# Two blocks of retention and feed-forward on 8 cores: other shapes for the first retention's products, the second's by pairs of heads, another order of steps

### Which function is being tuned?

```python
# first retention (after rotary embedding of q, k; D is the decay mask, lower triangular)
scores = jnp.einsum('bhsd,bhtd->bhst', Q, K) * D[None]
Y = jnp.einsum('bhst,bhtv->bhsv', scores, V)
# ... group norm of Y by head, gate, output weights

# second retention, by chunks of the sequence, state S carried between them
attn = jnp.einsum('bhid,bhjd->bhij', qb, kb) * mask
o_intra = jnp.einsum('bhij,bhjv->bhiv', attn, vb)
o_inter = jnp.einsum('bhid,bhdv->bhiv', qb * cross_dec[:, :, None], S)
S_new = gC[:, None, None] * S + jnp.einsum('bhjd,bhjv->bhdv', kb * k_dec[:, :, None], vb)
```

### What was edited?

The padded `va` goes: values are kept in `vv`. In block A the states are made by 64x64 tiles (four heads at once), and copied with a 0/1 column (`gm`) that keeps the two pairs' own parts; `carry` and `attend` compute the products with the queries masked for even and odd heads (`qm`) side by side, twice as many columns in each, and two new steps select the own half of each result: `y0`, `y1` on ScalarE and `sel0`, `sel1` on VectorE. `carry` and `attend` of both blocks are split in two halves, each behind its own mask. The states of both blocks lie in other halves of their banks. At the start, the weights' quantisation is computed without the moments of lane 0 between its steps, and the sum with the bias is on GpSimd ahead of the centring on ScalarE. There are 7 warming products, not 12. `ORDER` is new for every engine, with lane 0 ahead in it.

```diff
-WARM = (4, 2, 4, 2)
+WARM = (6, 1)
...
-    "tensor": ("ffn0A1 ffn0A0 ffn1A0 ffn1A1 turn0A0 turn1A0 kq0A0 turn0A1 vg0A0 turn1A1 kq0A1 vg0A1 kq1A1 vg1A1 "
-               "kqturn0A1 kq1A0 kqturn1A1 kqturn0A0 statesA1 vg1A0 scoresA1 kqturn1A0 statesA0 carryA1 scoresA0 "
-               "attendA1 yturn0A1 yturn1A1 carryA0 attendA0 yturn0A0 gturn0A1 yturn1A0 gturn1A1 wo0A1 wo1A1 "
-               "xturn0A1 xturn1A1 fin0A1 fin1A1 mturn0A1 gturn0A0 mturn1A1 rrow0A1 wo0A0 gturn1A0 up0A1 up1A1 "
...
+    "tensor": ("ffn0A0 ffn1A0 ffn0A1 ffn1A1 turn0A0 turn1A0 kq0A0 vg0A0 turn0A1 kq1A0 vg1A0 kqturn0A0 kq0A1 "
+               "kqturn1A0 statesA0 vg0A1 turn1A1 scoresA0 kq1A1 kqturn0A1 carry0A0 attend0A0 carry1A0 attend1A0 "
+               "vg1A1 kqturn1A1 yturn0A0 yturn1A0 statesA1 scoresA1 gturn0A0 gturn1A0 wo0A0 wo1A0 carry0A1 "
+               "xturn0A0 xturn1A0 attend0A1 fin0A0 fin1A0 carry1A1 mturn0A0 mturn1A0 attend1A1 rrow0A0 rrow1A0 "
...
-    "vector": ("valueA2 varA2 x10A0 x11A0 x10A1 x11A1 rot0A0 rot0A1 rot1A1 gate0A1 gate1A1 gate0A0 rot1A0 gate1A0 "
...
+    "vector": ("varA2 x10A0 x11A0 valueA2 x10A1 rot0A0 rot1A0 gate0A0 gate1A0 x11A1 rot0A1 mask0A0 mask1A0 rot1A1 "
+               "gate0A1 sel0A0 sel1A0 gate1A1 heads0A0 heads1A0 t20A0 rootsA0 t21A0 norm0A0 norm1A0 mask0A1 x20A0 "
...
             def states_a(b):
                 for c in range(NT):
                     for e in range(2):
-                        for g in range(G):
-                            rows = slice(32 * g, 32 * g + 32)
-                            v = va[b][keys_of(e), c, 2 * g:2 * g + 2, :]
-                            v = bass.AP(v.tensor, v.offset, [v.ap[0], [48, 2], [1, E0]])
-                            mm = nc.tensor.matmul(bank(b, 2 + e, c * 2 * E0, 2 * E0)[rows].rearrange("p (e n) -> p e n", e=2),
-                                                  kqr[b][keys_of(e), c // 2, c % 2, 0, rows], v, start=True, stop=True,
-                                                  skip_group_check=True)
+                        for g in range(2):
+                            rows = slice(64 * g, 64 * g + 64)
+                            mm = nc.tensor.matmul(bank(b, 2 + e, BANK // 2 + c * HC, HC)[rows],
+                                                  kqr[b][keys_of(e), c // 2, c % 2, 0, rows], vv[b][keys_of(e), c, rows],
+                                                  start=True, stop=True, skip_group_check=True)
                 mm.then_inc(s["state", b], 1)
...
+            def queries_of(b, rows, i):
+                c, e = i // 2, i % 2
+                first = (c % 2) * P + e * HC
+                return qm[b][rows, c // 2, :, first:first + HC]
+
+            def scores_a(b):
                 for c in range(NT):
                     for e in range(2):
                         for g in range(G):
                             rows = slice(32 * g, 32 * g + 32)
-                            if blk == A:
-                                at = bank(b, g, c * P, P)[keys_of(e)].rearrange("p (e n) -> p e n", e=2)
-                                first = (c % 2) * P + e * HC
-                                queries = qm[b][rows, c // 2, :, first:first + HC]
-                            else:
-                                at, queries = bank(b, g, c * HC, HC)[keys_of(e)], kt_at(b, rows, 2 * c + e, 1)
-                            mm = nc.tensor.matmul(at, kt_at(b, rows, 2 * c + e), queries, start=(c == 0), stop=True,
-                                                  skip_group_check=True)
+                            at = bank(b, g, c * P, P)[keys_of(e)].rearrange("p (e n) -> p e n", e=2)
+                            mm = nc.tensor.matmul(at, kt_at(b, rows, 2 * c + e), queries_of(b, rows, 2 * c + e), start=(c == 0),
+                                                  stop=True, skip_group_check=True)
                 mm.then_inc(s["sc", b], 1)
 
-            def carry_a(b):
+            def scores_b(b):
+                for c in range(NT):
+                    for e in range(2):
+                        for hd in range(H1):
+                            rows = slice(K1 * hd, K1 * (hd + 1))
+                            mm = nc.tensor.matmul(bank(b, hd, c * HC, HC)[keys_of(e)], kt_at(b, rows, 2 * c + e),
+                                                  kt_at(b, rows, 2 * c + e, 1), start=(c == 0), stop=True, skip_group_check=True)
+                mm.then_inc(s["sc", b], 1)
+
+            def y_of(b, rows, c, e):
+                return bank(b, e)[rows].rearrange("p (h c n) -> p h c n", h=2, c=NT)[:, :, c]
+
+            def carry_a(b, half):
+                rows = slice(64 * half, 64 * half + 64)
                 for i in range(1, NH):
-                    for g in range(G):
-                        rows = slice(32 * g, 32 * g + 32)
-                        mm = nc.tensor.matmul(bank(b, i % 2, i // 2 * HC, HC)[rows], um[b][rows, i - 1, 0:2 * E0],
-                                              kt_at(b, rows, i, 1), start=(i <= 2), stop=False, skip_group_check=True)
-                mm.then_inc(s["carry", b], 1)
-
-            def attend_a(b):
+                    nc.tensor.matmul(y_of(b, rows, i // 2, i % 2), um[b][rows, i - 1, :], queries_of(b, rows, i),
+                                     start=(i <= 2), stop=False, skip_group_check=True)
+
+            def attend_a(b, half):
                 for c in range(NT):
-                    for eh in range(2):
-                        for e in range(2):
-                            for g in range(G):
-                                at = ((g * NT + c) * 2 + eh) * HC
-                                mm = nc.tensor.matmul(bank(b, e, c * HC, HC)[32 * g:32 * g + 32],
-                                                      va[b][keys_of(e), c, 2 * g + eh, :], sc[b][keys_of(e), at:at + HC],
-                                                      start=False, stop=(eh == 1), skip_group_check=True)
+                    for e in range(2):
+                        for g in (2 * half, 2 * half + 1):
+                            rows = slice(32 * g, 32 * g + 32)
+                            at = (g * NT + c) * P
+                            mm = nc.tensor.matmul(y_of(b, rows, c, e), vv[b][keys_of(e), c, rows],
+                                                  sc[b][keys_of(e), at:at + P].rearrange("p (h n) -> p h n", h=2),
+                                                  start=False, stop=True, skip_group_check=True)
                 mm.then_inc(s["y", b], 1)
...
-            def carry_b(b):
+            def carry_b(b, half):
                 for i in range(1, NH):
-                    for hd in range(H1):
+                    for hd in (2 * half, 2 * half + 1):
                         rows = slice(K1 * hd, K1 * (hd + 1))
-                        mm = nc.tensor.matmul(y_at(b, hd, i // 2, i % 2), kt_at(b, rows, i, 1), um[b][rows, i - 1, :],
-                                              start=(i <= 2), stop=False, skip_group_check=True)
-                mm.then_inc(s["carry", b], 1)
-
-            def attend_b(b):
+                        nc.tensor.matmul(y_at(b, hd, i // 2, i % 2), kt_at(b, rows, i, 1), um[b][rows, i - 1, :],
+                                         start=(i <= 2), stop=False, skip_group_check=True)
+
+            def attend_b(b, half):
                 for c in range(NT):
-                    for hd in range(H1):
+                    for hd in (2 * half, 2 * half + 1):
                         for e in range(2):
...
-                elif step == "carry":
-                    wait(pe, "msk", b, 2 * n - 1)
-                    hold(step, blk, b, 0, BANK // 2)
-                    wait(pe, "msk", b, 2 * n)
+                    if blk == A:
+                        scores_a(b)
+                    else:
+                        scores_b(b)
+                elif step in ("carry0", "carry1"):
+                    wait(pe, "msk", b, u)
                     wait(pe, "um_sum", b, n)
                     if blk == A:
-                        carry_a(b)
-                    else:
-                        carry_b(b)
-                elif step == "attend":
-                    wait(pe, "carry", b, n)
-                    if blk == A:
-                        attend_a(b)
-                    else:
-                        attend_b(b)
+                        carry_a(b, half)
+                    else:
+                        carry_b(b, half)
+                elif step in ("attend0", "attend1"):
+                    wait(pe, "msk", b, u)
+                    if blk == A:
+                        attend_a(b, half)
+                    else:
+                        attend_b(b, half)
                 elif step in ("yturn0", "yturn1"):
-                    wait(pe, "yt", b, 1)
+                    wait(pe, "yt", b, 2)
...
             def centred(b):
                 wait(act, "var_in", b, 1)
-                for j in range(NT):
```

(173 more changed lines are left out.)

### What does the profiler show before the change?

One profiled execution on the slowest core, in us unless ns is written; L12 is line 12 of the kernel. 1 busy time (PEld: TensorE's weight loads), 2 busy tenths in 40 slices (PEclk: granted clock), 3 DMA queues, 4 the chain that ended last, 5 costly groups with the idle time before them and its releaser, 6 DMA issues.

```text
span 125.8 us, 4209 instructions; the slowest of 8 cores (122.3 to 125.8 us)
## 1 busy us (share of the span) xinstructions
PE 108.6 (86%) x1668; PEld 88.7 (71%) x1668; DVE 81.7 (65%) x260; ACT 75.2 (60%) x254; POOL 47.9 (38%) x97
## 2 busy tenths in 40 slices
PE   5696899986957379499999999999999999999990
PEld 1233678754845277288898888888689889898880
DVE  0157979957077738998359886258974837966641
ACT  4016598996622066389757895365597365589620
POOL 4706587259920005444507005029305518050000
PEclk9999999999599968999999999999999999999999
DMA  5799993000000000000000000000000000000013
GB/s 65 189 339 298 315 311 139 3 5 5 8 5 0 5 0 5 0 0 0 0 5 3 3 0 5 5 0 0 0 5 5 5 0 0 0 5 0 3 42 125
DMA packets 2211, 5.99 MB, mean 48 GB/s; under 512 B 384, under 2 KB 1040, under 8 KB 2192
## 3 DMA queue, kind: packets, MB, share of 16 engines
q1 hardware_dynamic: 2016, 5.70, 15.2%
q10 hardware_dynamic: 176, 0.02, 0.2%
HBM read 5.20 MB, written 0.52 MB: 46 GB/s over the span
## 4 chain that ended last, share of the span: by engine, by line
PE 61%; DVE 13%; DMA 8%; issue 7%; POOL 6%; ACT 2%; SPq 1%; DVEq 0%; POOLq 0%; ACTq 0%
PE ps L553 11%; PE ps L571 10%; PE ps L282 9%; DMA first<-in_first 8%; PE ps L269 5%; PE ps L326 4%; PE ps L365 3%; PE ps L344 3%; POOL grstd L779 3%; PE ps L510 2%; PE ps L451 2%; PE ps L334 2%; DVE work L946 2%; DVE work L1009 2%; PE ps L497 2%
## 5 line engine op out<-in xcount | busy, mean ns | idle before, releaser
L754 ACT ACTIVATE work<-ps,columns 128x256 f32<-128x256 f32 x32 | 14.7, 474 | 8.3 <-PE ps L553 8.0
L553 PE MATMUL ps<-xn,big 128*128 128x256 f32 x64 | 18.9, 392 | 0.0
L282 PE MATMUL ps<-wb,xt 128*128 128x256 f32 x48 | 11.5, 381 | 0.3 <-ACT vv L700 0.3
L553 PEld LDWEIGHTS ps<-xn,big 128*128 128x128 f32 x64 | 10.3, 190 | 1.0 <-issue 0.4
L946 DVE TENSOR_TENSOR work<-ps,small 128x1024 f32<-128x1024 f32 (+1 forms) x8 | 7.3, 953 | 5.3 <-PE ps L326 5.3
L779 POOL TENSOR_TENSOR grstd<-gve,mhalf 128x8 f32<-128x8 f32 x4 | 6.5, 1639 | 9.5 <-DVE gve L1059 9.5
L282 PEld LDWEIGHTS ps<-wb,xt 128*128 128x128 f32 x48 | 8.7, 190 | 1.7 <-ACT vv L700 0.7
L571 PE MATMUL ps<-w_c,work 128*128 128x129 f32 x64 | 8.8, 274 | 0.0
L571 PEld LDWEIGHTS ps<-w_c,work 128*128 128x128 f32 x64 | 8.3, 191 | 0.4
L571 PE MATMUL ps<-big,work 128*128 128x128 f32 x64 | 8.6, 275 | 0.0
L571 PEld LDWEIGHTS ps<-big,work 128*128 128x128 f32 x64 | 8.2, 192 | 0.5
(11 more groups left out here) (215 smaller groups left out, 290.0 us busy)
## 6 DMA issues: line engine op xcount, KB each, us to landing
both<-in_x SPq DMA_DIRECT2D x2, 512.0 KB, 7.0
rot<-in_rotb SPq DMA_DIRECT2D x2, 512.0 KB, 14.0
first<-in_first SPq DMA_DIRECT2D x1, 768.0 KB, 9.5
big<-in_big SPq DMA_DIRECT2D x1, 768.0 KB, 12.6
rot<-in_rota SPq DMA_DIRECT2D x1, 512.0 KB, 10.8
wb<-in_wb SPq DMA_DIRECT2D x1, 512.0 KB, 12.4
out_x<-both SPq DMA_DIRECT2D x4, 128.0 KB, 1.8
small<-in_small SPq DMA_DIRECT2D x1, 320.0 KB, 11.6
```

Source lines behind the costliest of these rows:

```text
L282: mm = nc.tensor.matmul(bank(b, k, j * width, width), src[:, j], w, start=True, stop=True, skip_group_check=True)
L553: nc.tensor.matmul(bank(b, 3 - half % 2, 0, T2), w1_s[:, f, :], xn[b][:, pair(h)].rearrange("p j n -> p (j n)"), start=True, stop=True, sk ...
L754: nc.scalar.activation(hid[b][:, h, f, :], bank(b, 3 - half % 2, 0, T2), ACT.Gelu_apprx_tanh, bias=b1_s[:, f:f + 1]).then_inc(s["act", b], 1)
```

### How long did it take before?

| | before |
|---|---|
| median of 3 runs | 127.67 us (126.77 to 128.28) |
| the profiled execution: its own time | 127.55 us |
| the profiled execution: span of the slowest core | 125.8 us (cores 122.3 to 125.8) |
| TensorE busy | 108.6 us, 86% |
| VectorE busy | 81.7 us, 65% |
| ScalarE busy | 75.2 us, 60% |
| GpSimd busy | 47.9 us, 38% |
| chain that ended last | PE 61%, VectorE 13%, DMA 8%, issue 7%, GpSimd 6%, ScalarE 2% |

### What was expected?

The prediction took TensorE to bound the kernel from 55 us on, with the change acting mostly ahead of that. Its sum was 127.7 - 6 - 1.5 + 3.9 = 124.1; it predicted 124.0 us, range 120.5 to 127.2.

### Did it help?

The edit cost 4.0% of the run time.

| | before | after |
|---|---|---|
| median | 127.84 us (126.76 to 128.35, 6 runs) | 132.73 us (132.04 to 133.42, 6 runs) |
| ratio, 95% interval | | 1.040 (1.034 to 1.046) |
| the profiled execution: its own time, span of its slowest core | 127.55, 125.8 us | 132.04, 130.3 us |
| mean of the eight cores' spans | 124.4 us | 128.3 us |
| TensorE busy, mean of the eight cores | 109.0 us | 114.4 us |

The change makes the kernel 4.0% slower. In the profiled execution of the changed kernel the cores of one die had a lower clock than those of the other, so rows of one core are taken from core 5, on the other die. Means over eight cores are over all of them.

What follows compares the result with a forecast made beforehand.

Steps and rivals of the forecast that it cites:

- the waits between 28 and 55 us would give back 6 of 11.5 us: First block's retention: 8.2 us TensorE idle plus 3.3 us of clock loss; running sequence 0 ahead returns about 6 us.
- the start would give back 1.5 us: Kernel start: VectorE work moved behind the first x1 and GpSimd's padding fills gone, giving back about 1.5 us.
- the carry costs 3.9 us more: Block A's carry: 28 products of about 128 ns, one tile in use; 2.0 us more per sequence, 3.9 for both.
- attend would be about even: Attend's products on TensorE: half as many at twice the width, so about even in time.

### Why was the prediction wrong?

The forecast was 124.0 us (120.5 to 127.2), faster; measured were 132.7 us and a ratio of 1.040. The main cause is two parts of the change together. The carry of block A (the part that the earlier chunks add) became 28 instructions of 64x64 tiles for each sequence, issued to one tile at a time: with nothing changed but their order of issue, so that two tiles work side by side, the kernel takes 0.994 of the time of the kernel before instead of 1.040 (127.5 us). And the load of `columns` (the biases and 0/1 masks) went from first to second place on ScalarE's queue: with that alone put back it takes 1.007 (129.3 us). With both it takes 0.974 (125.0 us). That is near the forecast by luck: in that kernel the carry costs 1.7 us more than before (4.4 against 2.7 us) and not the 3.9 forecast, and TensorE's idle time from 28 to 55 us is 5.1 us still, against 7.5 before.

- **That the waits between 28 and 55 us would give back 6 of 11.5 us. This step failed**, by the most of all. On core 5 the idle time there fell from 8.2 to 5.3 us, and the granted clock's cost stayed about 3.5 us (0.69 over 8 us and 0.90 over 10, against 0.81 over 9 and 0.84 over 10 before). Over the eight cores the idle time fell by 2.4 us (7.5 to 5.1) and the mean granted clock from 0.86 to 0.81 over these 27 us, which costs 1.4 us more of its pace: about 1 us came back in all. The waits were gathered into one hole: with sequence 0 ahead, its chain of head sums, root and norm stands alone, TensorE waits 3.3 us for the gated values, and the second sequence's carry comes after them in the list. In that chain two VectorE operations took 1.09 and 0.87 us where the same took 0.17 and 0.18 before, with GpSimd working at the time (rows below); no run changed this alone.

- **That the start would give back 1.5 us. This step failed**, by the swap of the two loads, a part of the diff that the prediction passed over. With the means of the value weights and the second sequence's moments behind the first x1 (the first residual sum on VectorE), it should start sooner; it started 1.2 us later on average (14.9 against 13.7 us), as `columns` landed up to 6.8 us after its issue. With the two loads in the old order it started at 11.9 us, 1.8 us sooner than before, so without the swap the term would have had its size. For the means of the weights the mechanism was right: in a kernel with the loads in the old order and the paired carry, the old lists, which put them ahead again, move that start from 11.8 to 13.8 us. For the moments it was not: in the new list they are still ahead of x1. Besides, the 16 products of the first linear part take 3.5 us on average against 2.5 before, and 3.2 with the loads in the old order; in the old kernel with the loads swapped they take 2.2. The 5 warming products less are a possible cause that no run tests.

- **That the carry costs 3.9 us more.** The mechanism, one tile in use and no overlap, was right; the size was off. Measured is 5.4 us (2.7 to 8.1 us, mean of the cores). The price of an instruction was good (119 ns against 128 forecast; what the forecast calls a product is an instruction, two of which make a product). The price of the old carry was read from a chain at a low granted clock (0.81 from 28 to 37 us, 0.56 in the row itself): 1.62 us, where it takes 0.98 at full clock. And part of the new carry falls behind the hole, where the clock is low: 14 instructions take 2.33 us on core 5 and 3.24 us on core 6, against 1.74 at full clock.

- **That attend would be about even.** It rose by 1.2 us (3.6 to 4.8), as each half is now issued alone between carries, and on five cores one half falls into the low clock. With its halves adjacent for the first sequence (the kernel with the paired carry) it is back at 3.7.

- **Was the order the cause?** The old lists of steps in the changed kernel gave 2.0 points back (1.020), which looked like it. But with `columns` first and the carry paired they gave nothing (0.979 against 0.974, intervals overlapping). The trace shows where their gain lay: they put the halves of carry and attend side by side (2.89 us for 28 instructions of carry, not 3.4, and 1.56 us for 64 of attend, not 2.2).

The terms overlap, as the low clock behind the hole is in the waits' term and in the carry's. Split without overlap, over the eight cores of the two traces: the mean span rose by 3.9 us (124.4 to 128.3). TensorE's idle time fell by 1.5 us (from 28 to 55 us 7.5 to 5.1, ahead of that 3.7 to 5.5, behind it 4.1 to 3.2), and its busy time rose by 5.4 us: carry +5.4, attend +1.2, the 16 products of the first linear part +1.0, the warming products -2.2.

The Trainium skill (TensorEngine Tiling (Array Packing), Key Properties) says that tiles work independently and different ones can run weight loads and products in parallel. The runs agree: 28 instructions on two tiles in turn took 1.75 us, as long as 14 on one. In this kernel the order of issue decided how much of it was had: 2.89 us for the same 28 when one tile's 14 stood directly ahead of the other's, and 2 x 1.74 us with attend between them.

The rows of the VectorE operations in question, timeline of VectorE on core 5, the changed kernel:

```profile
36.55 1.09 DVE L1039 SCALAR_TENSOR_TENSOR gve<-gve,ve_retA 128x16 f32<-128x16 f32 x1
38.00 0.87 DVE L1039 SCALAR_TENSOR_TENSOR gve<-gve,ve_retA 128x16 f32<-128x16 f32 x1
```

The kernel before:

```profile
38.88 0.17 DVE L1039 SCALAR_TENSOR_TENSOR gve<-gve,ve_retA 128x16 f32<-128x16 f32 x1
```

GpSimd on core 5, the changed kernel:

```profile
36.33 1.27 POOL L865 TENSOR_TENSOR gw<-gate,small 128x512 f32<-128x512 f32 x1 [4.18 <-DVE gate L1015]
37.56 1.27 POOL L865 TENSOR_TENSOR gb<-gate,small 128x512 f32<-128x512 f32 x1
```

Each of the two VectorE operations ends 0.04 us after the GpSimd operation beside it (37.64 after 37.60, 38.87 after 38.83). The traces of all four kernels with the new lists of steps have this overlap, and there the two take 1.08 to 1.09 and 0.86 to 0.87 us on every core; in the four with the old lists GpSimd does nothing at that time, and they take 0.17 to 0.18 us. It makes 1.6 us of the chain ahead of the hole of 3.3 us. As the lists differ as a whole, what it costs the kernel is not shown.

The Trainium skill (GPSIMD Engine Reference, Key points) says that GpSimd shares its SBUF interfaces with VectorE and contends with VectorE instructions that have two SBUF inputs. The rows fit that, as the two inputs of the VectorE operation lie in SBUF; no run here isolates it.

### What carries over to other kernels?

Fewer, wider products are no gain if they leave tiles of the array unused: count the instructions of one tile that stand in a row, and put those of other tiles between them (4.6% here). Read a diff's loads as carefully as its products: an 8 KB load moved one place back on its queue cost 3.3% in the changed kernel and 1.0% in the kernel before. And before a row's duration is used as the old price, look at the granted clock of its stretch.

### What was not expected of the hardware?

`columns`, 8 KB, landed 4.2 to 7.8 us after its issue over the cores of the four kernels that load it second on ScalarE's queue, and 2.4 to 3.7 us in the four that load it first, while SyncE's large loads run; `fab_s`, 16 KB, took 2.9 to 6.2 us as the second and 2.0 to 3.3 us as the first. The swap of the two lines moves the start of the first x1 by 2.9 us in the kernel before and by 3.0 in the changed one.

After the hole in TensorE's work the granted clock was half for several us (0.50 from 41 to 45 us on core 5, 0.50 from 41 to 50 us on core 6), one of its two levels, 1.2 of 2.4 GHz, and the 14 carry instructions took 3.24 us there instead of 1.74. The Trainium skill (TensorE: Matmul & The Clock Gate, Part 1) has these two states, an idle array at 1.2 GHz and a busy one at 2.4; the trace agrees, with a ratio of 1.9. At the start the two records part: the profile gives core 5 a clock of 1.00 from 9 to 17 us, while its 16 products of the linear part take 3.75 us there, against 1.95 in the kernel before.
